# One bias product per attention step, wider context weights, earlier weight split and scatters in a pre-norm attention and mixture-of-experts kernel

### What is the reference?

```python
# x: 32 sequences of 256 tokens, E = 128; 16 heads of 8; 8 experts with H = 256, two per token
h   = layernorm(x)
q, k, v = h @ Wq + bq, h @ Wk + bk, h @ Wv + bv
g   = softmax(q[:, 0] . k / sqrt(8)) @ v              # token 0 sees the whole sequence
loc = softmax(q[w] . k[w] / sqrt(8)) @ v[w]           # windows of 32 tokens: 1..32 and 129..160
ctx = concat(g, loc)                                  # zero for tokens outside the windows
x1  = x + ctx @ Wo + bo
xn  = layernorm(x1)
top, idx = top_k(xn @ gate, 2); w = softmax(top)
out = x1 + sum over the two experts of w * ((silu(xn @ w0) * (xn @ w1)) @ wo)
```

### What does the change do?

The last four tiles become batches of one tile each. Each attention step has one bias product over 67 rows, against a mask of rows, in place of one product for all rows and two for the window rows, and the context weights are widened from 33 to 128 columns. GpSimd's split of expert weights moves to just behind the scale of x, one step later. The normalisation of x1 takes its scale as a broadcast operand. Tiles 11 and 12 are scattered before the last scale, tiles 13, 14 and 15 after stores 2, 4 and 6. Scores and places of the last tiles, and the tables, move up by one to three blocks.

```diff
-    BATCHES = [(2 * i, 2 * i + 1) for i in range(NT // 2 - 1)] + [(NT - 2,), (NT - 1,)]
+    BATCHES = [(2 * i, 2 * i + 1) for i in range(NT // 2 - 2)] + [(t,) for t in range(NT - 4, NT)]
-    TABLE = 14
-    APART = 44
+    TABLE = 12
+    APART = 42
-        bias3, in_window = sb("bias3", [3, 2, E], bf16), sb("in_window", [3, 2, P], bf16)
+        bias_at, in_window = sb("bias_at", [67, 2, E], bf16), sb("in_window", [67, P], bf16)
-        C = sb("C", [P, NB, QC])
+        C = sb("C", [P, NB, P])
# sync
-            for i in range(2):
-                sp.dma_start(bias3[:, i], bias_parts[i:i + 1].rearrange("o r e -> o (r e)")).then_inc(bias_in, 16)
+            sp.wait_ge(ident_ready, 1)
+            for first, r, i in ((0, 0, 1), (0, 1, 1), (32, 0, 0), (64, 1, 0)):
+                sp.dma_start(bias_at[first:first + 3, r], bias_parts[i:i + 1].rearrange("o r e -> o (r e)")).then_inc(bias_in, 16)
# gpsimd
...
+            g.memset(bias_at[:], 0.0)
...
+                if 8 <= s < 8 + NE:
+                    rest_weights(s - 8)
                 if s == 2:
                     later_constants()
                 if has(s - 6):
                     scatter_tile(s - 6)
                 if has(s - 2):
                     scale2(s - 2)
-                if 7 <= s < 7 + NE:
-                    rest_weights(s - 7)
+            scatter_tile(NT - 5)
+            scatter_tile(NT - 4)
             scale2(NT - 1)
-            scatter_tile(NT - 5)
             for b in range(NBLK):
                 store_block(b)
-                for first, t in ((3, NT - 4), (7, NT - 3), (11, NT - 2), (17, NT - 1)):
-                    if first <= b < first + NB:
-                        c = t * NB + b - first
-                        scatter(batch_with(t), c)
+                for i, t in ((2, NT - 3), (4, NT - 2), (6, NT - 1)):
+                    if b == i:
+                        scatter_tile(t)
# scalar, block at which each is done
-  keep_base(LB - 2) 5, tanh(LB - 1) 7, keep_x2T(NT - 1) 8, keep_base(LB - 1) 10, tanh(LB) 14, keep_base(LB) 17
+  keep_base(LB - 3) before block 0
+  keep_base(LB - 2) 4, tanh(LB - 1) 6, keep_x2T(NT - 1) 7, keep_base(LB - 1) 9, tanh(LB) 12, keep_base(LB) 15
# vector
-                    last = v.tensor_scalar(XP[:, t * NB + j, XN:XN + E], XP[:, t * NB + j, X1:X1 + E],
-                                           mv2[:, j, 0:1], rstd2[:, j:j + 1], ALU.subtract, ALU.mult)
+                    last = v.scalar_tensor_tensor(XP[:, t * NB + j, XN:XN + E], XP[:, t * NB + j, X1:X1 + E], mv2[:, j, 0:1],
+                                                  rstd2[:, j:j + 1].broadcast_to([P, E]), ALU.subtract, ALU.mult)
...
-  places(LB - 2) 4, normalise2(NT - 1) 5, classes(LB - 1) 6, places(LB - 1) 9, top_two(NT - 1) 11, classes(LB) 13, places(LB) 16
+  places(LB - 2) 3, normalise2(NT - 1) 4, classes(LB - 1) 5, places(LB - 1) 8, top_two(NT - 1) 10, classes(LB) 11, places(LB) 14
# tensor
-                attn = F[:, 5].rearrange("p (j e) -> p j e", e=E)
-                mm(attn, ones_b[0:3, :], bias3[:, 1].unsqueeze(1).broadcast_to([3, NB, E]), start=True, stop=False)
+                mm(F[:, 5].rearrange("p (a x) -> p a x", x=2 * E), in_window[:],
+                   bias_at[:].rearrange("p r e -> p (r e)").unsqueeze(1).broadcast_to([67, NB // 2, 2 * E]), start=True, stop=False)
                 for j in range(NB):
-                    mm(F[0:QC, 5, j * E:(j + 1) * E], C[:, j], Wo[:], start=False, stop=False)
-                for r in range(2):
-                    last = mm(attn[:, r:NB:2], in_window[:, r], bias3[:, 0].unsqueeze(1).broadcast_to([3, 2, E]),
-                              start=False, stop=(r == 1))
+                    last = mm(F[:, 5, j * E:(j + 1) * E], C[:, j], Wo[:], start=False, stop=(j == NB - 1))
...
-  turn_x2(NT - 1) 7, rank_tokens(LB - 1) 8, score_experts(NT - 1) 10, rank_tokens(LB) 14
+  turn_x2(NT - 1) 6, rank_tokens(LB - 1) 7, score_experts(NT - 1) 9, rank_tokens(LB) 12
```

More of the change, by code:

```diff
@@ L384, in later_constants @@
                 g.memset(C[:], 0.0)
-                g.memset(in_window[:], 1.0)
+                g.memset(in_window[:], 0.0)
                 pool.drain()
-                g.memset(in_window[:, :, QC:P], 0.0)
-                g.memset(in_window[:, 1, 0:1], 0.0)
+                g.memset(in_window[0:3], 1.0)
+                g.memset(in_window[32:35, 0:QC], 1.0)
+                g.memset(in_window[64:67, 1:QC], 1.0)
+                pool.drain()
                 g.affine_select(out=before_b[:], in_=before_b[:], compare_op=ALU.is_ge, fill=0.0, base=-1,
@@ L620, in _ @@
             keep_x2T(NT - 2)
+            keep_base(LB - 3)
             for b in range(-2, NBLK + 2):
@@ L624, in _ @@
                     tanh(LB - 2)
-                if b == 5:
+                if b == 4:
                     keep_base(LB - 2)
+                if b == 6:
+                    tanh(LB - 1)
                 if b == 7:
-                    tanh(LB - 1)
-                if b == 8:
                     keep_x2T(NT - 1)
-                if b == 10:
+                if b == 9:
                     keep_base(LB - 1)
-                if b == 14:
+                if b == 12:
                     tanh(LB)
-                if b == 17:
+                if b == 15:
                     keep_base(LB)
@@ L927, in _ @@
                 if has(s - 3):
-                    top_two(s - 3, (s - 3) % 2 * NB)
+                    top_two(s - 3, BATCHES[batch_with(s - 3)].index(s - 3) * NB)
                 if s == 3:
@@ L949, in _ @@
                     top_two(NT - 2, 0)
+                if b == 3:
+                    places(LB - 2)
                 if b == 4:
-                    places(LB - 2)
+                    normalise2(NT - 1)
                 if b == 5:
-                    normalise2(NT - 1)
-                if b == 6:
                     classes(LB - 1)
-                if b == 9:
+                if b == 8:
                     places(LB - 1)
+                if b == 10:
+                    top_two(NT - 1, 0)
                 if b == 11:
-                    top_two(NT - 1, 0)
-                if b == 13:
                     classes(LB)
-                if b == 16:
+                if b == 14:
                     places(LB)
@@ L1078, in project_out @@
                     pe.wait_ge(pool_consts, 1)
-                    pe.wait_ge(bias_in, 2 * 16)
-                attn = F[:, 5].rearrange("p (j e) -> p j e", e=E)
-                mm(attn, ones_b[0:3, :], bias3[:, 1].unsqueeze(1).broadcast_to([3, NB, E]), start=True, stop=False)
+                    pe.wait_ge(bias_in, 4 * 16)
+                mm(F[:, 5].rearrange("p (a x) -> p a x", x=2 * E), in_window[:],
+                   bias_at[:].rearrange("p r e -> p (r e)").unsqueeze(1).broadcast_to([67, NB // 2, 2 * E]), start=True, stop=False)
                 for j in range(NB):
-                    mm(F[0:QC, 5, j * E:(j + 1) * E], C[:, j], Wo[:], start=False, stop=False)
-                for r in range(2):
-                    last = mm(attn[:, r:NB:2], in_window[:, r], bias3[:, 0].unsqueeze(1).broadcast_to([3, 2, E]),
-                              start=False, stop=(r == 1))
+                    last = mm(F[:, 5, j * E:(j + 1) * E], C[:, j], Wo[:], start=False, stop=(j == NB - 1))
                 last.then_inc(O_done, 1)
@@ L1276, in _ @@
                     rank_tokens(LB - 2)
+                if b == 6:
+                    turn_x2(NT - 1)
                 if b == 7:
-                    turn_x2(NT - 1)
-                if b == 8:
                     rank_tokens(LB - 1)
-                if b == 10:
+                if b == 9:
                     score_experts(NT - 1)
-                if b == 14:
+                if b == 12:
                     rank_tokens(LB)
```

### What did one profiled run look like?

One profiled execution on the slowest core, in us unless ns is written; L12 is line 12 of the kernel. 1 busy time (PEld: TensorE's weight loads), 2 busy tenths in 40 slices (PEclk: granted clock), 3 DMA queues, 4 the chain that ended last, 5 costly groups with the idle time before them and its releaser, 6 DMA issues.

```text
span 453.4 us, 13112 instructions
## 1 busy us (share of the span) xinstructions
PE 420.7 (93%) x3688; PEld 338.4 (75%) x3705; DVE 309.5 (68%) x1423; ACT 255.7 (56%) x818; POOL 255.1 (56%) x317
## 2 busy tenths in 40 slices
PE   7889999989999999989999949999999999999993
PEld 3568787767777777756877737788888888888882
DVE  4468888888888888867667728655555555555551
ACT  4877777767776777433554414455555555555551
POOL 4042225556666666504777774566666656666555
PEclk9999999999999999999999969999999999999997
DMA  5954001111111111235456666676544444444400
GB/s 159 238 143 162 2 2 49 51 47 51 48 48 46 42 41 44 70 83 147 146 164 191 200 184 183 178 211 187 168 131 116 131 129 121 141 128 133 120 27 16
DMA packets 43716, 50.75 MB, mean 112 GB/s; under 512 B 7018, under 2 KB 37998, under 8 KB 43646
## 3 DMA queue, kind: packets, MB, share of 16 engines
q1 hardware_dynamic: 34974, 28.65, 24.0%
q0 software_dynamic: 8672, 21.25, 13.3%
HBM read 26.25 MB, written 24.82 MB: 113 GB/s over the span
## 4 chain that ended last, share of the span: by engine, by line
PE 56%; issue 15%; DVE 8%; POOL 8%; POOLq 4%; ACT 3%; DVEq 2%; DMA 2%; SPq 1%; ACTq 0%
PE F L1220 14%; PE F L1197 9%; PE F L1198 7%; PE F L1199 7%; PE F L1210 6%; POOL low_rows L363 4%; PE F L1169 4%; POOLq L347 3%; POOL rstd L346 2%; PE F L1083 2%; DVE stats L650 1%; DMA xg<-low_rows 1%; ACT k_groups L492 1%; ACT q_heads L489 1%; DVE XP L690 1%
## 5 line engine op out<-in xcount | busy, mean ns | idle before, releaser
L568 ACT ACTIVATE sil<-F 128x256 f32<-128x256 f32 x140 | 53.8, 384 | 113.8 <-PE F L1199 113.8
L877 DVE TENSOR_TENSOR hid<-sil,F 128x256 f32<-128x256 f32 x140 | 58.8, 420 | 82.2 <-ACT sil L568 82.2
L374 POOL DMA_INDIRECT out_dram<-xg x70 | 67.9, 970 | 41.6 <-issue 26.5
L1220 PE MATMUL F<-W,hT 128*128 x560 | 89.7, 283 | 1.5 <-ACT hT L578 0.9
L374 POOL DMA_INDIRECT high_rows<-xg x70 | 68.2, 974 | 37.5 <-issue 22.8
L1220 PEld LDWEIGHTS F<-W,hT 128*128 128x128 f32 x560 | 74.0, 192 | 3.9 <-issue 2.5
L363 POOL DMA_INDIRECT low_rows<-XP,dst x64 | 63.6, 994 | 23.1 <-issue 19.9
L1197 PE MATMUL F<-W,x_hi 128*128 x140 | 68.1, 486 | 1.3 <-DVE x_lo L881 0.5
L353 POOL TENSOR_TENSOR rstd<-var,half_power 128x4 f32<-128x4 f32 x16 | 16.5, 1032 | 72.0 <-DVE var L683 72.0
L1198 PE MATMUL F<-W,x_hi 128*128 x140 | 55.7, 398 | 0.0
L1199 PE MATMUL F<-W,x_lo 128*128 x140 | 55.6, 397 | 0.0
(11 more groups left out here) (197 smaller groups left out, 814.9 us busy)
## 6 DMA issues: line engine op xcount, KB each, us to landing
xg<-low_rows SPq DMA_DIRECT2D x70, 130.0 KB, 2.4
xg<-high_rows SPq DMA_DIRECT2D x70, 130.0 KB, 2.2
XP<-_attn_hidden_states_dram SPq DMA_DIRECT2D x16, 256.0 KB, 5.3
W_in<-in_L_ffn_w_kernel_dram SPq DMA_DIRECT2D x2, 1024.0 KB, 8.9
low_rows<-pad_rows SPq DMA_DIRECT2D x9, 130.0 KB, 2.2
high_rows<-pad_rows SPq DMA_DIRECT2D x9, 130.0 KB, 2.5
high_rows<-xg POOLq DMA_INDIRECT x70, 3.2
out_dram<-xg POOLq DMA_INDIRECT x70, 2.2
```

Source lines behind the costliest of these rows:

```text
L374: g.indirect_dma_start(to, bass.IndirectOffsetOnAxis(ap=xg[:, q, col:col + 1].bitcast(u32), axis=0), src, None, bounds_check=last, oob_is_ ...
L568: s_.activation(sil[:, b % NUP], up_bank(b)[:, 0:H], ACT.Silu).then_inc(sil_ready, 1)
L877: v.tensor_tensor(hid[:, b % NUP], sil[:, b % NUP], up_bank(b)[:, H:2 * H], ALU.mult).then_inc(hid_ready, 1)
L1220: last = mm(Y[:, 0:E], hT[:, b % 2, c * P:(c + 1) * P], w2_[:, bass.ds(expert * (HC * E) + c * E, E)], start=(c == 0), stop=(c == HC - 1))
```

### What were the times without the change?

| what | before |
|---|---|
| median of 3 runs | 456.38 us |
| the profiled execution's own time | 455.17 us |
| its span in the trace | 453.4 us |
| TensorE busy | 420.7 us (93%) |
| VectorE busy | 309.5 us (68%) |
| ScalarE busy | 255.7 us (56%) |
| GpSimd busy | 255.1 us (56%) |
| mean granted TensorE clock | 0.987 |

### What was predicted before the run?

VectorE's in-order list was taken to hold the attention steps, and the last scatter's landing TensorE in the expert part. Sum: 456.4 - 4 + 2.5 - 8.5 = 446.4 us, range 441 to 452.

### Faster or slower?

Change in run time: -2.4%.

| what | before | after |
|---|---|---|
| median | 456.56 us (4 runs) | 445.76 us (443.64 to 447.65, 4 runs) |
| ratio to before | | 0.9755, 95% interval 0.9718 to 0.9792 |
| the profiled execution's own time | 455.17 us | 444.95 us |
| its span | 453.4 us | 443.2 us |

A forecast was written before the change was run, and what follows sets the result against it.

The forecast's parts named there:

- VectorE waits 0.34 us a step behind the bias products, and that wait goes: Attention steps: VectorE's wait for the output projection, 5.5 us in 16 steps, goes; about 0.3 us in 14 steps, 4 us.
- The moved weight split stands beside VectorE's loop and is worth nothing: Attention steps: moving the expert weight split only removes GpSimd work beside VectorE's loop; given nothing.
- The conversion took 0.66 us: Last attention step: tile 12's conversion alone, 0.66 us at the old size, part of the 2.5 us counted lost.
- The normalisation is worth nothing: Attention steps: the other form of the normalisation has the same elements; given nothing.
- A batch more costs 2.5 us ahead of the first block: Last attention step: tile 12's own batch has classes and places worked out ahead of the first block table; 2.5 us lost.
- Eight scatters into the idle stretch and the last four 20 us earlier free 8.5 us: Expert part: earlier scatters free TensorE's 7.5 us stall and some 2 us of slow products, less 1 us: 8.5 us saved.
- The new wait, put at 1 us: Expert part: a new, shorter wait allowed for after the scatters move, 1 us taken off the saving.
- 9.5 us were counted: Expert part: the stall of 7.5 us before TensorE resumes and some 2 us of slow products behind it, both freed.

The follow-up runs named there:

- The attention parts alone: Kernel before with new bias product, wide context weights, moved split and new normalisation; batches, scatter order and block numbers of last tiles as before: 449.71 us, ratio 0.9845.
- The tail alone: Kernel before with only single batches for the last four tiles and their block numbers and scatters as changed: 453.00 us, ratio 0.9935.

### Why the sum came out and its parts did not

The change took the kernel from 456.56 to 445.76 us; 446.4 us was forecast. The main cause is two separate gains. The attention parts alone gave 449.71 us, a ratio of 0.9845 or 7.1 us (interval 3.2 to 11.0 us; the traces show 5.0 us by the sum of x1 of tile 13): VectorE, whose list paces each attention step, hardly waits behind the bias products any more, its conversion of places is no longer held by GpSimd's weight split, and the split no longer delays the scale of x. The tail alone gave 453.00 us, a ratio of 0.9935 or 3.0 us: it removed the stall of 7.5 us before expert block 32, and paid for it with a new wait and a later first block. The forecast had 4 us for the first and 6 us for the second; the two errors nearly cancelled, so that the sum came so close is luck.

- **"VectorE waits 0.34 us a step behind the bias products, and that wait goes": the mechanism was right, and its worth near.** The wait fell from 5.5 to 1.2 us, and with the old products and the 33-column weights put back alone the kernel took 449.54 us, 3.8 us more than the changed one. Its size per step was read as even: of the 5.5 us, 1.7 us were one wait at the last tile and the rest nine waits of about 0.4 us. What its going pays is 0.52 us in every second step and nothing in the others, in which VectorE works out a batch's classes ahead of the sum.
- **"The moved weight split stands beside VectorE's loop and is worth nothing": this step failed.** With the split put back alone the kernel took 448.07 us, 2.3 us more than the changed one, and four attention steps took 46.59 us instead of 45.78. In the kernel before, GpSimd ran the split between two scales, so ScalarE waited 4.5 us in 7 of the steps for the scale of x; and the split held VectorE's conversion of places at 0.96 us instead of 0.17, in every second step. The chain of the kernel before ran through GpSimd's scales from about 60 to 153 us, which the forecast passed over: from tile 10's sum of x1 to tile 11's the split stood in the path itself, ahead of the bias products, and not beside it.
- **"The conversion took 0.66 us" was read as the operation's size; it was a hold.** A mean over fast and held instances was taken for a duration. In the changed kernel it is 0.17 us.
- **"The normalisation is worth nothing": right as far as can be seen**, 446.67 us with the old form.
- **"A batch more costs 2.5 us ahead of the first block": near, with some luck.** With the old tail put back, block 0 began 1.9 us earlier. The 2.5 us counted the held conversion at 0.66 us. Part of what the changed kernel loses there against the kernel before is a lower TensorE clock (0.81 of full speed between 182 and 200 us), which the run with the old tail shows too (0.82).
- **"Eight scatters into the idle stretch and the last four 20 us earlier free 8.5 us": right that GpSimd's list held block 32, wrong in size and in which edit did it.** Block 0 to block 32 became 5.3 us shorter, 66.25 to 60.97 us. The new wait, put at 1 us, was 2.35 us; from block 28 to 32, where the old stall and its slow products stood, 7.8 us were won (15.37 to 7.54 us), where 9.5 us were counted. And with tile 11's four scatters alone moved ahead nothing was won (458.24 us), as the first stores then waited for their results instead; with the last tile's scatters put back behind store 20 nothing was lost that the runs can show (446.78 us). So the first scatters moved only fill time that the stores wait anyway; those beyond them shorten the list by 1.28 us each (in that last run, 30 entries from 216.74 us on put the last scatter at 255.09 us); and moving the last tile's ahead gained nothing more up to block 32, and held store 7.

Two things stay open. One is the last 1.5 us won between block 48 and the end (153.45 to 151.91 us): the five kernels that scatter the last tile behind store 6 take 151.9 to 152.6 us there, the four that scatter it behind store 20 take 153.0 to 153.5 us, and no run shows why. The other is how the gain of the attention parts splits by medians, as the intervals of the runs with one edit undone overlap.

### What carries over to other kernels?

When an engine's list paces a step, look at what its slow instances run beside, not at the mean of a group: the operation that took 0.17 us in one step and 0.96 us in the next was held here by another engine, and moving that other work was worth about as much as removing a wait. In a list that runs in order, moving an entry ahead gains only if the entries it leaves behind are ready to run; count the list from the first entry that no longer waits. And two edits on one path can add up, so undo each alone before crediting one.

### What did the runs show of the hardware?

GpSimd's subtraction of 128x512 elements (1.26 us) held a VectorE conversion of 128x8 elements until its end, to within 0.04 us in each of three instances between 100 and 170 us of the kernel before. The Trainium skill, page "SBUF — State Buffer", section "🔬 SBUF: two separate sides", says that these two engines take a shared pair of ports as an exclusive lock for a whole instruction, for VectorE where its operation runs in a two-port mode or has two inputs in SBUF; the trace agrees, with 0.96 us held against 0.17 us free. In the changed kernel the split meets the normalisation instead, and costs less there. Timeline of the changed kernel:

```profile
125.32 1.27 POOL L370 TENSOR_TENSOR W<-W_in,W 128x512 fp32r<-128x512 f32 x1
...
125.96 1.57 DVE L696 SCALAR_TENSOR_TENSOR XP<-XP,mv,rstd 128x128 f32<-128x128 f32 x4
...
138.32 1.21 DVE L696 SCALAR_TENSOR_TENSOR XP<-XP,mv,rstd 128x128 f32<-128x128 f32 x4
```

Four normalisations take 1.57 us where the split reaches 0.63 us into them, 1.21 us where it reaches 0.27 us into them (it ran from 137.32 to 138.59 us), and 1.13 us where none runs (at 184.51 us).

TensorE's clock fell in a place where it had hardly stood still. Stretches of the changed kernel (busy us of PE, PEld, DVE, ACT, POOL, then the granted clock), and one of the run with the old tail:

```profile
190.00:193.00 3.00, 2.63 (x27) 2.27 (x26) 2.59 (x20) 0.28 (x1) 1.49 (x2) 0.99 0.00 0
193.00:196.00 3.00, 2.95 (x13) 2.38 (x14) 2.42 (x16) 0.51 (x2) 2.39 (x3) 0.50 0.25 89
```

```profile
193.00:196.00 3.00, 2.80 (x11) 1.45 (x8) 1.62 (x11) 0.38 (x1) 0.00 (x0) 0.56 0.52 153
```

The clock is at 1.2 GHz from 193 to 199 us; the longest time that TensorE stood still just before was 1.18 us, near 187.5 us. The kernel before kept 2.4 GHz there. Executions of one kernel differ in their mean clock: the changed one took 443.64 us at a mean granted clock of 0.991, 444.95 at 0.987 and 447.65 at 0.983.
